# A two-layer graph kernel: the last tile's product split by banks, and other orders of work on TensorE and VectorE

## The edit

`tile_products` takes the banks to fill. Of the last tile's product, the first bank's part now runs right behind the score rows, and the second bank's part where the whole stood; only the second part signals that the tile is used. `count_behind(4)` moves from ahead of `turn(0)` to behind the spread weights of the first block. On VectorE, `new_rows(u + 2)` stands between the two slot codes of unit `u` for `u` of 2 and 3, and no longer at the start of the next unit.

```diff
@@ vector
             for u in range(UNITS):
                 if u + 1 < UNITS:
-                    if u not in (1, 2):
+                    if u not in (1, 2, 3, 4):
                         new_rows(u + 1)
                     if u + 1 in BY_VECTOR:
                         first_rows(u + 1)
...
                     new_rows(u + 2)
                 if u + 2 < UNITS:
                     code_slot(4 * u + 8)
+                    if u in (2, 3):
+                        new_rows(u + 2)
                     code_slot(4 * u + 9)
@@ tensor
-            def tile_products(n):
+            def tile_products(n, banks=(0, 1)):
...
-                for q in (2 * half, 2 * half + 1):
+                for q in (2 * half + v for v in banks):
...
-                last.then_inc(tiles_used, 1)
+                if 1 in banks:
+                    last.then_inc(tiles_used, 1)
...
             tile_products(2 * S - 2)
             pe.wait_ge(moved, Q)
             scores_in_rows()
+            tile_products(2 * S - 1, (0,))
             count_behind(0)
...
             for c in range(1, 4):
                 count_behind(c)
-            tile_products(2 * S - 1)
-            count_behind(4)
+            tile_products(2 * S - 1, (1,))
             turn(0)
...
             spread_weights(0)
+            count_behind(4)
             count_behind(5)
```

## What the kernel has to compute

```python
# layer 0 (adj_preln), L0: a gated graph layer
h = relu(layernorm(x))
A = adj - diag(adj)
node_support = concat([(A > 0) @ h, (A < 0) @ h])
edge_output = gru_cell(node_support, h, w_ih_e, w_hh_e, b_ih_e, b_hh_e)
hw = h @ W_gat
h_plus, h_minus = (A > 0) @ hw, (A < 0) @ hw
e_plus  = leaky_relu(concat([h_plus, h_minus]) @ a_gat)
e_minus = leaky_relu(concat([h_minus, h_plus]) @ a_gat)
att = softmax(where(A < 0, e_minus, where(A > 0, e_plus, -9e15)), axis=1)
node_output = gru_cell(att * A @ hw, h, w_ih_n, w_hh_n, b_ih_n, b_hh_n)
x = x + d[:, None] * edge_output + d[:, None] * node_output   # d = diag(adj)
# layer 1: decayed sum over the last 100 neighbours of each row
h = relu(layernorm(x))
rank = cumsum(adj != 0, axis=1); deg = rank[:, -1:]; k = minimum(deg, 100)
pos = rank - (deg - k)
w = (adj != 0) * where(pos > 0, 0.5 ** (k - pos), 0)
x = x + w @ (h @ weight) + bias
```

## The kernel as it stood

| | before |
|---|---|
| median of 3 runs | 341.47 us (341.32 to 342.81) |
| the profiled execution's own time | 342.5 us |
| its span, first to last instruction | 340.6 us |
| TensorE matmul busy (PE) | 329.5 us, 97% |
| VectorE busy (DVE) | 264.4 us, 78% |
| ScalarE busy (ACT) | 257.5 us, 76% |
| GpSimd busy (POOL) | 148.5 us, 44% |
| mean granted TensorE clock | 0.994 of full |

### Profiler output for the unedited kernel

The page is one execution under the profiler, slowest core; times in us unless marked ns, Lnnn a source line. Parts: engine busy times, 40 slices in busy tenths (PEclk is TensorE's granted clock), DMA queues, the critical chain, the costliest instruction groups (busy, mean ns, idle before and its releaser), DMA issues.

```text
span 340.6 us, 7223 instructions
## 1 busy us (share of the span) xinstructions
PE 329.5 (97%) x2685; PEld 176.4 (52%) x2688; DVE 264.4 (78%) x626; ACT 257.5 (76%) x257; POOL 148.5 (44%) x248
## 2 busy tenths in 40 slices
PE   7999999999999999999999989989999999999994
PEld 5454455554455544455544545754555545555554
DVE  4568676777766777767777877998999999999924
ACT  3768685877677757577675687899898999989900
POOL 5222252143233224323323100147796577978870
PEclk9999999999999999999999998999999999999999
DMA  7999999999999999999999402220020000000003
GB/s 257 408 405 415 403 366 359 392 373 348 345 341 347 365 349 349 338 350 349 359 349 347 168 2 62 64 55 9 2 64 2 0 2 3 0 3 2 0 4 130
DMA packets 14664, 72.27 MB, mean 212 GB/s; under 512 B 3040, under 2 KB 4896, under 8 KB 6560
## 3 DMA queue, kind: packets, MB, share of 16 engines
q1 hardware_dynamic: 14384, 71.69, 57.6%
q10 hardware_dynamic: 240, 0.07, 0.1%
HBM read 68.60 MB, written 1.05 MB: 204 GB/s over the span
## 4 chain that ended last, share of the span: by engine, by line
PE 80%; DVE 10%; ACT 3%; issue 2%; POOL 2%; DMA 1%; SPq 0%; ACTq 0%
PE ps L950 80%; DVE signs L759 2%; DMA tiles<-in_adj 1%; DVE signs L754 1%; ACT signs L435 1%; DVE r_t L816 1%; DVE r_t L814 1%; ACT counts L455 1%; DVE tiles L798 1%; DVE h L769 1%; DVE nn_t L828 0%; DVE moments L837 0%; DVE nn_t L804 0%; DVE r_t L818 0%; DVE signs L601 0%
## 5 line engine op out<-in xcount | busy, mean ns | idle before, releaser
L435 ACT ACTIVATE signs<-tiles 128x2048 fp8e4<-128x2048 f32 x64 | 121.8, 1904 | 45.8 <-DVE tiles L690 38.1
L950 PE MATMUL ps<-tiles,h 128*64 128x512 f32 x512 | 123.7, 598 | 0.7 <-DVE tiles L690 0.7
L950 PEld LDWEIGHTS ps<-tiles,h 128*64 128x64 f32 x512 | 42.9, 138 | 43.5 <-issue 34.5
L950 PE MATMUL ps<-signs,rest_f 128*64 128x512 fp8e4 (+1 forms) x364 | 60.6, 379 | 0.0
L950 PE MATMUL ps<-signs,low_b 128*64 128x512 fp8e4 (+1 forms) x364 | 60.6, 379 | 0.0
L348 POOL TENSOR_TENSOR rest_f<-h 128x64 f32<-128x64 f32 x32 | 17.5, 548 | 98.7 <-PE ps L950 86.8
L586 DVE TENSOR_SCALAR signs<-signs 128x1024 uint16<-128x1024 uint16 x61 | 25.9, 425 | 35.3 <-PE ps L950 35.3
L601 DVE TENSOR_TENSOR signs<-room_t,signs 128x1024 uint16<-128x1024 uint16 x61 | 44.2, 724 | 0.1
L950 PE MATMUL ps<-signs,h 128*64 128x512 fp8e4 x256 | 40.1, 379 | 0.8 <-ACT signs L435 0.5
L488 ACT ACTIVATE signs<-signs,flag_off 128x2048 int16<-128x2048 uint8 x20 | 39.4, 1993 | 1.5 <-PE ps L950 1.4
L950 PEld LDWEIGHTS ps<-signs,h 128*64 128x64 bf16 x256 | 17.8, 110 | 35.2 <-issue 33.6
(11 more groups left out here) (151 smaller groups left out, 494.1 us busy)
## 6 DMA issues: line engine op xcount, KB each, us to landing
tiles<-in_adj SPq DMA_DIRECT2D x63, 1024.0 KB, 5.1
tiles<-tiles SPq DMA_DIRECT2D x16, 128.0 KB, 2.4
tiles<-in_adj SPq DMA_DIRECT2D x2, 512.0 KB, 4.5
xs<-in_x SPq DMA_DIRECT2D x4, 192.0 KB, 8.0
out<-xs SPq DMA_DIRECT2D x3, 256.0 KB, 2.8
out<-xs SPq DMA_DIRECT2D x2, 128.0 KB, 2.7
xs<-in_x SPq DMA_DIRECT2D x2, 64.0 KB, 4.7
xs<-in_x SPq DMA_DIRECT2D x1, 128.0 KB, 9.4
```

Of the source, the lines that this page charges most:

```text
L435: act.activation(signs[:, it * (2 * N) + u * TW:it * (2 * N) + (u + 1) * TW].bitcast(FP8), tiles[:, u * TW:(u + 1) * TW], ACT.Sign, accum_ ...
L950: return pe.matmul(dst, lhsT, rhs, start=start, stop=stop, skip_group_check=True)
```

## Timing with the edit

New time over old: 0.9954, so close to no change.

The changed kernel takes 340.58 us (median of 10 runs, 340.23 to 341.81), the kernel before, run beside it, 342.21 us (10 runs, 341.25 to 342.81). The ratio is 0.9954, with a 95% interval of 0.9932 to 0.9977: 1.6 us faster (0.8 to 2.3 us). The times of the kernel before come in two groups; in a longer list of 35 runs, 15 lie at 341.14 to 341.64 us and 20 at 342.45 to 343.71 us, and none between (of the ten above, one, 341.92 us, lies between). The mean granted clock of the whole execution goes with the group: 0.997 to 0.999 in the 15, 0.993 to 0.995 in the 20. The profiled execution of before (342.5 us) is of the upper group, that of after (340.47 us, span 338.5 us) is one of the seven of its ten that lie at 340.23 to 340.62 us, so the two profiles differ by more (2.1 us of span) than the medians do.

What follows compares the result with a forecast made beforehand. TensorE was taken to bound the kernel nearly throughout, the change acting on two of its few waits. Gains of 1.1 and 0.8 us, together 1.9 us, took 341.5 us to 339.6 us, range 338.6 to 341.3 us.

Steps and rivals of the forecast that it cites:

- Half of the product fills the gap, the other half is done before the weights, 1.1 us gained: Between sweep and decayed products: half the last tile's product fills the 0.84 us gap; spread starts near 206.5, not 207.81.
- even at the lower clock: Last tile's product: its other half and the turn would be done before the weights, or just about, even at lower clock.
- TensorE waits 0.84 us for the score rows' copy: Between sweep and decayed products: a TensorE wait of 0.84 us, which half the product (about 0.95 us) would fill.
- The wait of 1.14 us for the row step: Hidden products wait behind two slot codes (2.35 us); moved between them, the step runs about 1.2 us earlier; 0.8 us counted.
- The same move in the unit after removes no wait: VectorE's row step, one unit later: moving it between the slot codes too was said to take away no wait.
- The counter-case: TensorE, idle before the weights, gets 1.2 GHz over spread and gates (about 1.4 us lost); loop waits return the rest; about 341.5 us.

## Afterwards

### Why the prediction was right in its range and wrong in one of its reasons

The main cause of the measured 1.6 us is two things. VectorE's row step in the third unit of its loop, moved between two slot codes, takes 1.00 us away: from the rows' product ahead of the cells that had waited for this step to the rows' product of the next unit, the three profiles with the move show 14.64 us, and the five without it 15.63 to 15.65 us. The work put into TensorE's gap behind the score rows keeps the granted clock at 2.4 GHz over the last tile's product, which saves 1.2 us in those executions in which it used to fall, 20 of 35 of the kernel before. The mean granted clock of an execution tells them apart: 0.993 to 0.995 in these 20, 0.997 to 0.999 in the 15 shorter ones. Of all executions with a clock on record, 42 of the 74 in which no part of the product is computed in the gap have a mean clock of 0.995 or less, and none of the 44 in which half of it is.

- **The time.** 339.6 us (338.6 to 341.3) and a gain of 1.9 us were forecast, and 340.58 us and a gain of 1.6 us were measured. The gain was near, in part by luck: TensorE's share was put too high (1.1 us, where 0.65 us came on average, as worked out below) and VectorE's too low (0.8 us, where 1.00 us came). The gain of 0.46% lies within the 0.5% that was given a chance of 0.42, not above it, which was given 0.52. The time itself lies 1.0 us above the forecast, most of it since the sum began at 341.5 us, the median of three runs, two of them of the shorter kind (341.32 and 341.47 us); over ten runs the kernel before took 342.21 us.

- **Half of the product fills the gap, the other half is done before the weights, 1.1 us gained: the size fits the profile, the reason was wrong.** The profile after shows 1.22 us, but the new order of work gains nothing where the clock holds. A second profile of the unchanged kernel, in an execution of 341.58 us, had the whole product in its old place take 1.94 us at a granted clock of 1.00, where the first profile had 3.31 us at 0.60. There the stretch from the start of the second to last tile's product to the rows' product of the third unit took 70.24 us, against 71.57 with the fall and 70.35 after the change: at full clock the new order is 0.11 us longer, not shorter. With half of the product computed one extra time in the gap and nothing moved, so with more work, the kernel took 341.61 us where it had taken 342.48 (ratio 0.9984, 0.9971 to 0.9998), and the product took 1.94 us. With the rooms' product moved behind the spread and nothing put into the gap, the clock fell again (0.55, a product of 3.32 us) and the time was 342.62 us, no better. The failed step is the reading of the 3.31 us, whose clock of 0.60 the forecast had seen, as work of which a part has to be taken off the path; the low clock itself was the cost, and the gap was the place where it could be prevented. Whether the split would also have gained "even at the lower clock", as the forecast said, is not shown, since the clock fell in no execution with the new order.

- **"TensorE waits 0.84 us for the score rows' copy": only in part.** A rooms' product stands there in program order, and the profile of before lacks its record. A profile with the same order on TensorE that has the record shows 0.36 us of waiting ahead of it. The half product fills the gap all the same; counted from the second to last tile's product it delayed the weights by 0.07 us, where 0.2 us had been allowed for.

- **The clock was taken as part of every execution.** The forecast put 1.1 us on all of them. The fall occurs in 20 of 35 executions of the kernel before, so TensorE's part is worth, as an estimate from the profiles, 20/35 x 1.22 - 15/35 x 0.11 = 0.65 us on average. TensorE's part alone took 341.70 us against 342.48, ratio 0.9987 (0.9969 to 1.0005), not clear of zero, and its lowest time, 341.30 us, is no lower than the 341.14 us of before. One program, the kernel before, showed a clock of 0.60 and of 1.00 over the same product. The section on the clock gate in the Trainium skill's page "TensorE: Matmul & The Clock Gate" ("What's actually happening") says that the gate follows how busy the engine has been and is not aligned with the start of a kernel, so the point of change varies between runs. This case agrees that it varies between executions; what decides it in one of them no run here shows.

- **The wait of 1.14 us for the row step goes: right, and its gain was sized too small.** I counted 0.8 us, for new waits on VectorE and ScalarE, which were busy 38.95 and 38.55 of 40 us there. No new wait is listed. The stretch from one unit's rows to the next fell from 15.64 to 14.64 us, TensorE was then busy 39.99 of 40 us, and the 1.00 us stayed to the end. VectorE's part alone had a lowest time of 340.15 us, 0.99 us below the lowest of before. In the second sweep ScalarE's listed waits for VectorE's codes come to 2.0 us before and after, so by the profiles the later slot code kept neither ScalarE nor TensorE waiting.

- **"The same move in the unit after removes no wait": right.** With that move put back, the kernel took 340.49 us (340.20 to 340.93), and the cells of both units ran without a listed wait.

- **The counter-case, an idle microsecond before the weights that brings the clock down over the spread and gates: the idle time came, the fall did not show.** TensorE waited 1.10 us for the weights, and the granted clock of that stretch and of the one behind it was 1.00, in all three profiles that have this wait.

The parts add up only roughly: 0.65 us on average and 1.00 us make 1.65 us, where 342.21 x (1 - 0.9954) = 1.6 us were measured by the medians, but the averages of the same runs (342.07 and 340.76 us) differ by 1.3 us. What stays open is the reason of that rest: three of ten times of the changed kernel lie 0.5 to 1.2 us above the others (341.12 to 341.81 us), four of 12 with TensorE's part alone about 0.8 us above, and three of 12 with half of the product computed one extra time about 1.0 us above. Their mean clocks are 0.997 to 1.000, so they are not the fall, which shows as 0.993 to 0.995. No profile fell on one of these.

### What to carry to other kernels

When a product takes 1.7 times as long in one place as in others, as here (3.31 against 1.94 us), read the granted clock of that stretch first. Here the time was lost to the clock, and half a product put into the gap ahead, even one of no use, kept it. If the times of a kernel fall into two groups, one profile tells of one group, and the median of a few runs hangs on which group holds more of them; here a second profile showed that 1.33 us, 0.4% of the time, were in the clock alone, and the mean granted clock of each execution told which group it was in. A short step that another engine waits for belongs ahead of long steps of the same engine whose results are wanted later, even where that engine is 97% busy, as VectorE was here: the move gained 1.00 us.

### What the runs showed of the hardware that was not expected

The same instructions in the same order, with a short gap in TensorE's work (0.84 us in both profiles, part of it a rooms' product without a record) followed by matmuls of eight columns and one, were granted a mean of 0.60 of full clock over the next product in one execution and 1.00 in another. Of the four profiles without a part of the product in that gap, two show the fall (0.60 and 0.55) and two do not; of the four with half a product in it, none does. By the mean clock of each execution, the fall is in 42 of 74 without and in none of 44 with it. While the clock was low the eight instructions of the product took 3.31 and 3.32 us, else 1.94 us. A wait of 1.09 or 1.10 us right ahead of the spread, behind a full-clock product and a transpose, was followed by a clock of 1.00 in all three profiles that have it.
